# Turned down weights kept in DRAM for the second expert stage, and the first stage's accumulating store replaced by gather, add and scatter

**Trace summary.** How to read it: one execution, slowest core, us unless ns; L and a number is a source line. 1 busy time by engine, 2 the same in 40 slices (tenths; PEclk the granted TensorE clock), 3 DMA queues, 4 the chain that set the end, 5 groups by cost and what they waited for, 6 DMA issues and landing times. The chain is left out here.

```text
span 7128.9 us, 119188 instructions
## 1 busy us (share of the span) xinstructions
PE 6745.1 (95%) x32880; PEld 5386.9 (76%) x32881; DVE 4389.0 (62%) x5918; ACT 2316.8 (32%) x3591; POOL 1764.9 (25%) x2033
## 2 busy tenths in 40 slices
PE   5799999999999969999979999969999999999998
PEld 2588888888888857888867777757787778777776
DVE  8775767667666656666653444446666566675765
ACT  5322323222323225555542222222222222222221
POOL 0333333333333300000000000014343343333333
PEclk9899999999999979999989999989999999999999
DMA  8887777778787721111122222267878767777775
GB/s 287 168 155 142 148 149 144 150 136 157 142 165 141 134 80 45 50 47 44 48 84 93 106 103 105 106 147 164 183 162 180 168 162 172 174 175 173 175 177 128
DMA packets 713722, 974.76 MB, mean 137 GB/s; under 512 B 43185, under 2 KB 576177, under 8 KB 709296
## 3 DMA queue, kind: packets, MB, share of 16 engines
q1 hardware_dynamic: 586368, 596.46, 39.4%
q0 software_dynamic: 108864, 344.03, 19.2%
q10 hardware_dynamic: 18432, 33.56, 1.3%
HBM read 756.83 MB, written 239.60 MB: 140 GB/s over the span
## 5 line engine op out<-in xcount | busy, mean ns | idle before, releaser
L720 POOL DMA_INDIRECT m_xg<-normalized_rows,m_x_at x1080 | 1112.2, 1030 | 474.5 <-issue 230.8
L76 PE MATMUL m_ps_g<-m_w_hi,m_x_hi 128*128 128x512 f32 x2112 | 861.3, 408 | 96.0 <-DVE m_x_lo L950 80.3
L76 PE MATMUL m_ps_o<-m_w_hi,m_m_hi 128*128 128x512 f32 x2112 | 839.7, 398 | 16.9 <-DVE m_m_lo L987 11.4
L77 PE MATMUL m_ps_g<-m_w_lo,m_x_hi 128*128 128x512 f32 x2112 | 839.7, 398 | 0.0
L78 PE MATMUL m_ps_g<-m_w_hi,m_x_lo 128*128 128x512 f32 x2112 | 838.9, 397 | 0.0
L77 PE MATMUL m_ps_o<-m_w_lo,m_m_hi 128*128 128x512 f32 x2112 | 838.7, 397 | 0.0
L78 PE MATMUL m_ps_o<-m_w_hi,m_m_lo 128*128 128x512 f32 x2112 | 838.2, 397 | 0.0
L76 PE MATMUL m_ps_u<-m_w_hi,m_x_hi 128*128 128x512 f32 x2112 | 837.3, 396 | 0.0
L78 PE MATMUL m_ps_u<-m_w_hi,m_x_lo 128*128 128x512 f32 x2112 | 837.1, 396 | 0.0
L77 PE MATMUL m_ps_u<-m_w_lo,m_x_hi 128*128 128x512 f32 x2112 | 836.7, 396 | 0.0
L716 POOL COPY m_x_at<-x_rows_at 128x4 int32 (+1 forms) x270 | 131.1, 485 | 2557.8 <-POOLq L160 2376.2
(11 more groups left out here) (267 smaller groups left out, 12267.4 us busy)
## 6 DMA issues: line engine op xcount, KB each, us to landing
m_nat_gate_down<-n_L_ffn_gate_weight_dram SPq DMA_DIRECT2D x264, 512.0 KB, 10.5
m_nat_up<-in_L_ffn_up_weight_dram SPq DMA_DIRECT2D x264, 512.0 KB, 14.2
m_nat_gate_down<-n_L_ffn_down_weight_dram SPq DMA_DIRECT2D x256, 512.0 KB, 12.8
attention_weights<-s_prob_t ACTq DMA_DIRECT2D x128, 256.0 KB, 2.1
v_prob_t<-attention_weights SPq DMA_DIRECT2D x32, 1024.0 KB, 5.8
m_xg<-normalized_rows,m_x_at POOLq DMA_INDIRECT x1080, 6.5
r_x_rows<-in_L_attn_x_dram SPq DMA_DIRECT2D x8, 2048.0 KB, 8.8
normalized_rows<-r_x_rows SPq DMA_DIRECT2D x8, 2048.0 KB, 6.6
```

The costliest lines, as they stand in the source:

```text
L76: nc.tensor.matmul(out, x_hi, w_hi, start=start, stop=False)
L77: nc.tensor.matmul(out, x_hi, w_lo, start=False, stop=False)
L720: nc.gpsimd.indirect_dma_start(xg[:, t.par, b * 256:(b + 1) * 256], None, self.xn.rearrange("n (a h) -> (n a) h", a=4), bass.IndirectOffse ...
```

**Starting point.**

- time, median of 3 runs: 7125.74 us (7124.88 to 7130.75)
- the profiled execution: time / span: 7130.75 us / 7128.9 us
- granted TensorE clock, mean: 0.98
- busy: TensorE / VectorE / ScalarE / GpSimd: 95% / 62% / 32% / 25%
- HBM read / written: 756.83 MB / 239.60 MB

**Computes.**

```python
def ffn(hidden_states, gate_weight, up_weight, down_weight, topk_idx, topk_weight):
    x = hidden_states.reshape(-1, h)                       # 4096 x 1024
    flat_expert, flat_weight = topk_idx.reshape(-1), topk_weight.reshape(-1)
    perm = jnp.argsort(flat_expert)
    tok_sorted = jnp.repeat(jnp.arange(n), top_k)[perm]
    group_sizes = jnp.bincount(flat_expert, length=n_experts).astype(jnp.int32)
    xs = x[tok_sorted]
    g = jax.lax.ragged_dot(xs, jnp.swapaxes(gate_weight, 1, 2), group_sizes)
    u = jax.lax.ragged_dot(xs, jnp.swapaxes(up_weight, 1, 2), group_sizes)
    hmid = jax.nn.silu(g) * u
    o = jax.lax.ragged_dot(hmid, jnp.swapaxes(down_weight, 1, 2), group_sizes)
    o = o * flat_weight[perm][:, None]
    return jnp.zeros((n, h), dtype=x.dtype).at[tok_sorted].add(o)

x = x + 0.5 * ffn(layernorm(x), ...)
x = x + attn(layernorm(x), wq, wk, wv, wo, inv_freq)
x = x + 0.5 * ffn(layernorm(x), ...)
```

**Change tried.** In m1, the accumulating store (`add_rows`) is gone: both stages now gather the sums, add them on VectorE in one instruction, and scatter them. Unused places of a tile no longer go to spare rows behind the result but to a row number outside it, which the scatter drops. In m1 each expert's turned down weights are also written to DRAM (`turned_down`, 2 MB an expert), and the next gate turn waits until the write has landed. In m2 the down weights are loaded from there, straight to `turned_gate_down`, as soon as the gate's low part has been taken from it; the loads of the natural down weights and their turns on VectorE are left out, and the next gate weights are loaded when the present ones have been turned.

```diff
--- before.py
+++ after.py
...
@@ -170,9 +171,9 @@
             self.held, = self.sems(ctx, "all", "held")
             dram = lambda name, shape: nc.dram_tensor(name, shape, F32).ap()
             self.xn = dram("normalized_rows", (N, D))
-            self.x1_slots = dram("after_first_moe", (N + P, D))
-            self.x1 = self.x1_slots[0:N, :]
+            self.x1 = dram("after_first_moe", (N, D))
             self.attn = dram("attention_weights", (NT, P, HEADS * P))
+            self.turned_down = dram("turned_down_weights", (E, P, 8 * BANK))
             self.out_rows = self.out.rearrange("b s h -> (b s) h")
 
             self.ident = self.sb(ctx, "ident", [P, P])
...
@@ -541,7 +538,7 @@
                         last = nc.vector.tensor_scalar(self.x_rows_at[a * Q:(a + 1) * Q, b, :], quads[b * Q:(b + 1) * Q, :],
                                                        4.0, float(a), ALU.mult, ALU.add)
                 link(last)
-                link(nc.vector.tensor_scalar(empty[:], found, 0.0, spare[:], ALU.is_equal, ALU.mult))
+                link(nc.vector.tensor_scalar(empty[:], found, 0.0, float(NOWHERE), ALU.is_equal, ALU.mult))
                 link(nc.vector.scalar_tensor_tensor(self.slot_rows[:, 0:TILES, 1], found, -1.0, empty[:], ALU.add,
                                                     ALU.add))
                 link(nc.vector.tensor_scalar(self.slot_rows[:, TILES:, :], self.slot_rows[:, 0:1, :], 0, None,
...
@@ -588,7 +585,7 @@
             up_d = self.up.rearrange("e (b s) (a h) -> e a s b h", s=Q, a=4)
             down_d = self.down.rearrange("e (b s) (a i) -> e a s b i", s=Q, a=4)
             GATE, UP, DOWN = range(3)
-            adds = routing is not None
+            keeps, kept = routing is not None, routing is None
             nat_gd = sb("nat_gate_down", [P, UNIT])
             nat_u = sb("nat_up", [P, UNIT])
             nat = (nat_gd, nat_u, nat_gd)
...
@@ -693,18 +691,39 @@
 
                 if not routing:
                     load_first(sp)
+                def kept_rows(e):
+                    rows = self.turned_down
+                    return rows[e] if isinstance(e, int) else rows[bass.ds(e, 1)].rearrange("o p w -> (o p) w")
+
                 def expert(e, e_next, e_after):
-                    load_after(DOWN, e, GATE, e_next)
-                    load_after(UP, e_next, UP, e_after)
-                    load_after(GATE, e_next, DOWN, e_next)
-
-                load_after(GATE, 0, DOWN, 0)
-                load_after(UP, 0, UP, 1)
+                    if keeps:
+                        load_after(DOWN, e, GATE, e_next)
+                        sp.dma_start(kept_rows(e), turned_gd[:]).then_inc(down_moved, 16)
+                        load_after(UP, e_next, UP, e_after)
+                        load_after(GATE, e_next, DOWN, e_next)
+                    else:
+                        sp.wait_ge(lo_done[GATE], e * PAIRS + PAIRS)
+                        sp.dma_start(turned_gd[:], kept_rows(e)).then_inc(down_moved, 16)
+                        load_after(UP, e_next, UP, e_after)
+                        load_after(GATE, e_next, GATE, e_after)
+
+                if keeps:
+                    load_after(GATE, 0, DOWN, 0)
+                    load_after(UP, 0, UP, 1)
+                else:
+                    load_after(GATE, 0, GATE, 1)
+                    load_after(UP, 0, UP, 1)
                 with sp.Fori(0, E - 2) as j:
                     expert(j, j + 1, j + 2)
                 expert(E - 2, E - 1, E - 1)
 
-                load_after(DOWN, E - 1, GATE, E - 1)
+                if keeps:
+                    load_after(DOWN, E - 1, GATE, E - 1)
+                    sp.dma_start(kept_rows(E - 1), turned_gd[:]).then_inc(down_moved, 16)
+                    sp.wait_ge(down_moved, E * 16)
+                else:
+                    sp.wait_ge(lo_done[GATE], E * PAIRS)
+                    sp.dma_start(turned_gd[:], kept_rows(E - 1)).then_inc(down_moved, 16)
                 sp.wait_ge(nat_in[GATE], E * 64 + 64)
 
             @block.gpsimd
...
@@ -735,18 +754,6 @@
                         bounds_check=N - 1, oob_is_err=False).then_inc(stored, 16)
                     self.hold(pool, stored, (n + 1) * 16)
 
-                def add_rows(n):
-
-                    if not (isinstance(n, int) and n == 0):
-                        pool.wait_ge(stored, n * 16)
-                    nc.gpsimd.tensor_copy(sums_at[:], self.slot_rows[:, bass.ds(n, 1), :].rearrange("p o k -> p (o k)")
-                                          ).then_inc(sums_at_set, 1)
-                    pool.wait_ge(sums_at_set, n + 1)
-                    self.hold(pool, added, n + 1)
-                    nc.gpsimd.indirect_dma_start(
-                        target, bass.IndirectOffsetOnAxis(ap=sums_at[:, 1:2], axis=0), sums[:], None,
-                        compute_op=ALU.add).then_inc(stored, 16)
-
                 used = used_count(pool)
 
                 def step(t, ahead=True):
...
@@ -754,28 +761,21 @@
                     def body():
                         if ahead:
                             gather(At(t.n + 3, None, 1 - t.par))
-                        if adds:
-                            add_rows(t.n - 1)
-                        else:
-                            scatter(t.n - 1)
-                            load_sums(t)
-
-                    finish = add_rows if adds else scatter
-                    when(pool, used > t.n, body, lambda: when(pool, used > t.n - 1, lambda: finish(t.n - 1)))
+                        scatter(t.n - 1)
+                        load_sums(t)
+
+                    when(pool, used > t.n, body, lambda: when(pool, used > t.n - 1, lambda: scatter(t.n - 1)))
 
                 gather(At.const(0), True)
                 gather(At.const(1), True)
-                if not adds:
-                    load_sums(At.const(0))
+                load_sums(At.const(0))
                 gather(At.const(2))
                 gather(At.const(3))
                 step(At.const(1))
                 pairs(pool, 2, TILES - 3, step)
                 step(At.const(TILES - 2), False)
                 step(At.const(TILES - 1), False)
-                when(pool, used > TILES - 1, lambda: (add_rows if adds else scatter)(TILES - 1))
-                if adds:
-                    self.hold(pool, stored, used * 16)
+                when(pool, used > TILES - 1, lambda: scatter(TILES - 1))
 
             @block.tensor
             def _(pe):
...
@@ -855,8 +855,11 @@
             @block.scalar
             def _(act):
                 def hi(kind, e):
+                    if kept and kind == DOWN:
+                        act.wait_ge(down_moved, e * 16 + 16)
                     for i in range(PAIRS):
-                        act.wait_ge(turned_done[kind], e * PAIRS + (i + 1))
+                        if keeps or kind != DOWN:
+                            act.wait_ge(turned_done[kind], e * PAIRS + (i + 1))
                         nc.scalar.copy(w_hi[:, block_of(kind, i), :].rearrange("p k w -> p (k w)"),
                                        turned_pair(kind, i)).then_inc(hi_done[kind], 1)
 
...
@@ -903,12 +906,16 @@
             def _(dve):
                 def turn(kind, e, first=False):
 
+                    if kept and kind == DOWN:
+                        return
                     dve.wait_ge(nat_in[kind], e * 64 + 64)
                     if not first:
                         if kind == DOWN:
                             dve.wait_ge(lo_done[GATE], e * PAIRS + PAIRS)
                         elif kind == GATE:
                             dve.wait_ge(lo_done[DOWN], e * PAIRS)
+                            if keeps:
+                                dve.wait_ge(down_moved, e * 16)
                         else:
                             dve.wait_ge(lo_done[UP], e * PAIRS)
                     for i in range(PAIRS):
...
@@ -951,13 +958,6 @@
                                             ALU.subtract).then_inc(xlo_done, 1)
 
                 def accumulate(n):
-                    if adds:
-                        if not (isinstance(n, int) and n == 0):
-                            dve.wait_ge(stored, n * 16)
-                        dve.wait_ge(down_done, n + 1)
-                        nc.vector.tensor_scalar(sums[:], ps_o[:], self.slot_w[:, bass.ds(n, 1)], None,
-                                                ALU.mult).then_inc(added, 1)
-                        return
                     dve.wait_ge(sums_in, n * 16 + 16)
                     dve.wait_ge(down_done, n + 1)
                     nc.vector.scalar_tensor_tensor(sums[:], ps_o[:], self.slot_w[:, bass.ds(n, 1)], sums[:], ALU.mult,
...
@@ -989,7 +989,7 @@
                                             ALU.subtract).then_inc(mlo_done, 1)
                     if not last:
                         turn_x(n + 2)
-                    if not first:
+                    if not first and keeps:
```

(14 more changed lines are left out.)

**Predicted.** The prediction took TensorE to bound both expert stages. From 7126 us it added 46 for the first stage's round trip and 10 for the weight write, and took off 27 for the second stage: 7155 us, range 7105 to 7230.

**Outcome.** Run time went up by 2.5%.

The kernel after takes 7306.3 us (median of 4 runs, 7303.32 to 7309.35) against 7125.57 us before (median of 4), a ratio of 1.0252 with a 95% interval of 1.0234 to 1.0270. The forecast was 7155 us. The profiled execution spans 7307.9 us, 179.0 us more than before.

What follows compares the result with a forecast made beforehand.

Steps and rivals of the forecast that it cites:

- the addition: Whole kernel: the terms summed as 7126 + 46 + 10 - 27 = 7155 us.
- the round trip at +46 us: First stage: gather, add, scatter replaces the accumulating store; at the second stage's pace, 131 x 0.36 = +46 us.
- the write at +10 us: First stage: writing 32 x 2 MB, with the next gate turn waiting, costs +10 us; VectorE's slack hides most.
- The upward case: Every expert: weight writes lengthen gathers and gate turns, 2 to 3 us each, past 7210 us; no separate chance given.
- 27 were forecast: Second stage: gives back 27 us of its 46 us excess, by judgement; the round trip stays.
- two reasons: Second stage: 128 of 520 transposes go, 155 us of VectorE time; down loads become long rows, so gathers land earlier.

**Why the prediction was wrong.**

**The main cause.** The kernel became 179 us slower because two costs in the first expert stage, each small alone, fall on the same VectorE slack and the same DMA engines. With only the weight write and its wait added, the first stage lost 11.4 us; with only the round trip of the sums (gather, add, scatter in place of the accumulating store) it lost 56.6 us; with both it lost 222.7 us. So 154.7 us, most of the loss, exist only together. Once an expert, the gate load, the weight write and the up load, 2 MB each, are on their way while the sums are scattered and gathered: one such scatter took 14.4 us, and one with no weights on the way, two tiles later, 3.6 us. The round trip from a scatter to the next add was 20.9 us in the slow tiles with the round trip alone and 25.3 us with both; with the add and the hand-over, some 2.2 us, that makes 27.4 us on average from add to add with both, and TensorE needs 17.3 us for a tile. The program has VectorE do the sums and the turns ahead of the middle product of a tile, so a late sum or a late turn makes that product late, and TensorE, which transposes it next, stands still: between 500 and 2500 us it waited for it 105.5 us with both, 18.1 us with the round trip alone, and not at all with the write alone.

**The step that failed is the addition.** The prediction priced the round trip at +46 us, from the second stage's pace, and the write at +10 us "since most of a stall of some us is hidden by VectorE's slack". Both are close to what each costs alone, 56.6 and 11.4 us. They were added, to 56 us for the first stage, as if each had the slack to itself. In the kernel with the weight write alone VectorE spent 8.5 us of 2000 waiting for the write; in the kernel with both it spent 126.2 us so. The slack that hid the write had been used up by the wait for the sums, and the sums came later because of the write. Taking away the gate turn's wait, with the write moving as many bytes at the same place in the queue but out of another buffer, gave back 44.1 us; issuing that write later, behind the load of the down weights, gave back another 52.0 us.

**The upward case had the right mechanism and too small a size.** It allowed, on top of the sum, 2 to 3 us an expert for gathers and gate turns that the write makes longer. On top of the 56 us that the sum has for the first stage, that stage lost 166.7 us, or 5.2 us an expert. Part of that is the clock. Between 500 and 2500 us TensorE was busy 1882.9 us instead of 2000, and its granted clock was 0.97 instead of 1.00, which is about 0.03 x 2000 = 60 us more. The matmuls agree: 8008 in that stretch where there were 8786, at 0.228 us each (2000 / 8786) 177 us of work, which is the 117 us of gaps and 60 us. After one gap its clock was a mixture of 1.2 and 2.4 GHz for some us (granted 0.63), with 15 matmuls in 5 us where there are 23 at 2.4 GHz. The Trainium skill, "TensorE: Matmul & The Clock Gate", Part 1, says that the default is the throttled state and that activity releases it; the trace agrees, with a granted clock of 1.00 from 500 to 2500 us of the kernel before, where TensorE had no gap.

**Volume alone was not it.** In the kernel with the weight write alone the DMA engines were busy 0.84 of the time and TensorE 1995.0 of 2000 us; in the kernel with both they were busy 0.78 and TensorE 1882.9. What the write meets matters: with the accumulating store one landing lies between a tile's product with its weight on VectorE and the next tile's; the round trip puts two in a row there.

**The second stage was judged right in kind and too low in size.** It gave back 45.9 us where 27 were forecast, all of its excess over the first stage before. The forecast named two reasons, VectorE's transposes and the DMA engines. With the 128 transposes put back as idle work the second stage stayed at 2262.1 us, so it was not VectorE. What remains is the DMA side: between 5200 and 7000 us the share fell from 0.78 to 0.66, and the longest round trip from a scatter to the next add from 21.4 to 17.5 us; with the 2.2 us of the add and the hand-over that is 2.4 us above a tile, and TensorE had no gap. That the long rows of the down loads did this was not tried by itself.

**The later write still met a round trip.** With the gate turn's wait gone and the write issued later, the first stage still lost 126.6 us, 70.0 more than with the round trip alone, though its slow trips were no longer (20.0 us against 20.9). The timelines show where most of that lies: the write now fell on the next scatter, and the add behind the slow one came 19.6 us after it, against 17.1 us with the round trip alone. By estimate that is 32 x 2.5 = 80 us, less 32 x 0.6 = 19 us for the slow turn itself, 21.8 against 22.4 us. Counted so, what the slow adds exceed 17.3 us by, once or twice an expert, is 5.1, 6.8, 8.5 and 10.1 us with the round trip alone, with the later write, with the write at its first place but no gate wait, and with both as changed; the losses are 1.8, 4.0, 5.6 and 7.0 us an expert. So some 3 us an expert were absorbed in each, and the rest was paid.

**What stays open.** That two late adds in a row cost the 70 us is read from the timelines and was not tried by itself: a run with the write issued by ScalarE still later in the expert (+135.2 us in the first stage) had a delay of its own, 76.2 us in which VectorE idled with no cause in the profile. How the 5.2 us an expert split between the longer transfers and the use of the same slack was not separated either.

**What to carry to other kernels.**

Slack is one account: when a change adds two things that draw on the slack of the same engine and the same DMA engines, price the pair at the one tile in which they meet, not each by itself. For a read-modify-write through DRAM that every tile has to go through, compare the tile's time with the whole turn, from add to add, and with the slowest turn, beside all that is in flight then, not with the median; here some 3 us an expert above the tile's 17.3 us cost nothing, and nearly all above that was lost. And an engine that was busy all the time can pay for a gap twice, once for the gap (117 us of 2000 here) and once for the clock after it (60 us).

**What the runs showed of the hardware.**

- The accumulating store of 512 KB a tile loads the DMA engines about as much as the gather and the scatter that do its work: in the first stage (500 to 2500 us) the share was 0.77 at 147 GB/s with the accumulating store and 0.77 at 171 GB/s with gather and scatter alone in its place.
- The 512 KB scatters and gathers of the sums landed 3.4 to 14.3 us after their issue in the first stage after (500 to 2500 us), by what else was in flight. The Trainium skill, "DMA: Bandwidth & Descriptors", "Anatomy of one DMA", fits a time of about 2.0 us plus the bytes over 436 GB/s, which by estimate is 3.2 us for 512 KB; the trace agrees in quiet stretches (3.4 us to landing at the least, 3.6 us from the issue to GpSimd's next instruction), and with three loads or writes of 2 MB in flight the measured 14.4 us counts.
- A write of 2 MB from SBUF to DRAM, in 128 rows, landed in 8.4 us (median) where ScalarE issued it, late in the expert, and in 20.3 us where it went out between two weight loads of 2 MB.
